# A float32 averaging matmul replaced by two rounded ones behind a GpSimd split, and eight transposes of h put into transpose mode

## The chip, the core and the metric

The kernel runs on one core of one Trainium2 chip. The metric is the device time of one execution in microseconds (us). Three runs of the kernel before gave a median of 4064.27 us (4063.75 to 4064.32). A profile of one further execution gives the rows quoted here.

## The reference, cut to what matters

The input x holds 16 images of 256 channels by 32x32 pixels (1024 tokens), in float32. Each image goes through a transformer block and then a second attention layer:

```python
x_ln = layer_norm(x_flat, g1, beta1)          # mean and variance over the 256 channels of each token
q, k, v = split(x_ln @ w_qkv.T)               # 8 heads of 32
y = x_flat + softmax(q k^T / sqrt(32)) v @ w_proj.T + b_proj
y = y + relu(layer_norm(y, g2, beta2) @ w1.T + b1) @ w2.T + b2
...
f, g, h = wf x + bf, wg x + bg, wh x + bh     # second layer, 32 channels each
x0 = h softmax(f^T g)^T
out = (wv x0 + bv) * gamma + x
```

The change touches the means and variances of the first `layer_norm`, and the transposition of `h`.

## The kernel before, in words

**Layout.** Channels lie on the 128 partitions in two tiles (CT = 2), the 1024 tokens along the free dimension in two chunks of 512 (NCH = 2; chunk n is `columns(n)`). PSUM is used as `maxp` (two banks) and `lin` (three pairs of banks).

**Precision.** Most products are made of float32r operands, each value split into a rounded part HI and the rest LO; three rounded matmuls give one product (`triple`, L561). float32r matmuls show as one record each. Some matmuls keep plain float32 operands and show as two records each: the probabilities with the values (L672, L675), the averaging matmuls (L622, L626) and the transposition of `h` (L784).

**Loop over images.** `image(pl, it)` runs 16 times: once as START, 14 times as LOOP, once as LAST. Its 32 attention steps (two groups of heads, 16 steps each) issue on TensorE four score matmuls (`head_scores`, L650), the product with the values of the step before (`step_pv`, L672 and L675) and, between them, pieces of a hand-written list (`loop_segments`). That list is a ring of uses of two or three PSUM banks: row maxima of coming scores (L614, reduced by VectorE at L1156), output projections (L630, added by VectorE at L1181), and the LayerNorm of the **next** image: `("mean", 0, 0)` in step 3, `("var", 0, 0)` in step 5, `("mean", 0, 1)` in step 7, `("var", 0, 1)` in step 10. The second index 0 means the next image's first LayerNorm (k = 0), 1 the second LayerNorm of the image in hand (k = 1); the last is the chunk. Every engine takes the uses in list order, so a use that is late holds what is behind it in TensorE's queue.

**The next image's LayerNorm.** `first_norm` on GpSimd starts when VectorE has finished the x0 of the image before (L1140, `x0_ready`). `add_inputs` (L476) adds the two channel tiles into `sq[:, 0, 0:512]`; TensorE multiplies by a constant 128x128 matrix `avg` of 1/256 (L622), so that every partition holds the mean; VectorE subtracts it from xc (L1172); ScalarE squares (L848); `add_squares` (L482) adds the two tiles of squares; TensorE averages (L626); VectorE adds epsilon (L1177); ScalarE makes a guess of the reciprocal root (L854, L856); `scale` on GpSimd (L490 to L499) refines it and scales xc; ScalarE rounds into `nrm` HI (`norm_hi`, L862) and VectorE subtracts for LO (`norm_lo`, L1228). GpSimd has 20 instructions an image in all. For the very first image this chain runs alone, as FIRST, with nothing beside it.

**h.** In the second layer h comes out beside f in partitions 96 to 127. ScalarE copies it to SBUF (`h_rows`, L1031), TensorE transposes it in eight pieces of 128 tokens as matmuls with a 32x32 identity (L784, 16 records), ScalarE copies the result (L1035). In TensorE's queue behind h stand the rest of the second layer's maxima (`layer1`) with pieces of the next image's keys, and the next image's values (L580). `vals1` is the second half of those values; it reads `nrm`.

Of the kernel before, what the change touches and what calls it, by code (L numbers as in the profile page):

```python
# [31 lines left out]
F32 = mybir.dt.float32  # L32
F32R = mybir.dt.float32r
# [4 lines left out]
P = 128  # L38
# [42 lines left out]
def attention_layers(nc, x, wqkv, wproj, w1, w2, wfgh, wv, vecs, out):  # L81
# [93 lines left out]
    def uses_up_to(pl, it, use):  # L175

        return pl.uses_before + it * len(LOOP.uses) + pl.uses.index(use) + 1
# [8 lines left out]
    with ExitStack() as ctx:  # L186
        def sb(name, shape, dt=F32):
            return ctx.enter_context(nc.sbuf_tensor(name, shape, dt))

        def sem(name):  # L190
            return ctx.enter_context(nc.semaphore(name))
# [7 lines left out]
        wv_s = sb("wv_s", [3 * DH, C], F32R)  # L199
        vec = sb("vec", [P, V_COLS])  # L200
        bias = sb("bias", [P, B_COLS])
        avg = sb("avg", [P, P])
        ones = sb("ones", [P, DH])
        ident = sb("ident", [P, P])
        three_halves = sb("three_halves", [P, 1])
# [24 lines left out]
        def guess(g, n):  # L230
            return {(0, 0): y[:, 0, 0:CH], (1, 1): y[:, 0, CH:2 * CH]}.get((g, n), sq[:, 0, CH:2 * CH])

        att_copy, x0_recips = den, quot
        x0 = sq[0:DH, :, CH:2 * CH]
        h_rows = sq[NEG:P, 0, :]
# [25 lines left out]
        x_loaded = sem("x_loaded")  # L261
        squared = [sem(f"squared{k}") for k in range(2)]
        log_ready = [sem(f"log_ready{k}") for k in range(2)]
        inputs_added = [sem(f"inputs_added{k}") for k in range(2)]
        squares_added = [sem(f"squares_added{k}") for k in range(2)]
        guess_ready = [sem(f"guess_ready{k}") for k in range(2)]
# [70 lines left out]
        def pair(name):  # L337
            return lin[:, PAIR[name], :, :]
# [4 lines left out]
        def mean_temp(k, n):  # L343

            return sq[:, 0, 0:CH] if k == 0 else sq[:, 0, temps(k, n)]
# [5 lines left out]
        def temps(k, n):  # L351

            return columns(1 if k == 0 else 1 - n)
# [105 lines left out]

        @block.gpsimd  # L460
        def _(pool):
            nc.gpsimd.memset(avg[:, :], 1.0 / C).then_inc(consts_ready, 1)
            nc.gpsimd.memset(ones[:, :], 1.0).then_inc(consts_ready, 1)
            nc.gpsimd.memset(three_halves[:, :], 1.5).then_inc(consts_ready, 1)
            pool.wait_ge(consts_ready, 3)
            nc.gpsimd.memset(ks[NEG:NEG + 1, :, :].bitcast(F32), 1.0).then_inc(ones_ready, 1)
            pool.wait_ge(ones_ready, 1)
            nc.gpsimd.memset(ident[:, :], 0.0).then_inc(consts_zeroed, 1)
            pool.wait_ge(consts_zeroed, 1)
            nc.gpsimd.affine_select(out=ident[:, :], in_=ident[:, :], compare_op=ALU.not_equal, fill=1.0, base=0,  # L470
                                    pattern=[[-1, P]], channel_multiplier=1).then_inc(consts_ready, 1)


            def add_inputs(k, image, n):
                src = norm_source(k)
                nc.gpsimd.tensor_tensor(mean_temp(k, n), src[:, 0, columns(n)], src[:, 1, columns(n)],  # L476
                                        ALU.add).then_inc(inputs_added[k], 1)

            def add_squares(k, image, n):
                a, b = sq[:, 0, temps(k, n)], sq[:, 1, temps(k, n)]  # L480
                pool.wait_ge(squared[k], image * NCH + n + 1)
                nc.gpsimd.tensor_tensor(a, a, b, ALU.add).then_inc(squares_added[k], 1)  # L482

            def scale(image, n):
                a, r = sq[:, 0, temps(0, n)], sq[:, 1, temps(0, n)]
                turn = image * NCH + n
                pool.wait_ge(guess_ready[0], turn + 1)
                nc.gpsimd.tensor_tensor(a, a, r, ALU.mult).then_inc(newton[0], 1)  # L490
                pool.wait_ge(newton[0], turn * 4 + 1)
                nc.gpsimd.tensor_tensor(a, a, r, ALU.mult).then_inc(newton[0], 1)
                pool.wait_ge(newton[0], turn * 4 + 2)
                nc.gpsimd.tensor_tensor(a, a, three_halves[:, 0:1].to_broadcast([P, CH]), ALU.add).then_inc(newton[0], 1)
                pool.wait_ge(newton[0], turn * 4 + 3)
                nc.gpsimd.tensor_tensor(a, a, r, ALU.mult).then_inc(newton[0], 1)
                pool.wait_ge(newton[0], turn * 4 + 4)
                for t in range(CT):
                    last = nc.gpsimd.tensor_tensor(xc[:, t, columns(n)], xc[:, t, columns(n)], a, ALU.mult)  # L499
                last.then_inc(normed[0], 1)  # L500

            def first_norm(pl, it):
                image = image_next(pl, it)
                if pl.previous:
                    pool.wait_ge(x0_ready, it * NCH)
                pool.wait_ge(x_next_loaded, (image + 1) * DMA)
                add_inputs(0, image, 0)
                add_squares(0, image, 0)
                pool.wait_ge(ring_read, uses_up_to(pl, it, ("mean", 0, 0)))
                add_inputs(0, image, 1)  # L510
                scale(image, 0)
                add_squares(0, image, 1)
                scale(image, 1)

            def image(pl, it):
                if pl.more:
                    first_norm(pl, it)
                for n in range(NCH):
                    pool.wait_ge(ring_read, uses_up_to(pl, it, ("proj", n, CT - 1)))
                    add_inputs(1, it, n)  # L520
                    add_squares(1, it, n)

            first_norm(FIRST, 0)
            image(START, 0)
            for it in range(1, IMGS - 1):
                image(LOOP, it)
            image(LAST, IMGS - 1)
# [3 lines left out]
        def _(pe):  # L531
# [53 lines left out]
            def values(half, tiles=range(4)):  # L585
# [3 lines left out]
                if 3 in tiles:  # L589
                    last.then_inc(job_ready, 1)  # L590

            def ring(pl, it, segment, part=0, parts=1):

                uses = pl.segments[segment]
                for use in [uses[i] for i in split_evenly(len(uses), parts, part)]:
# [9 lines left out]
                    if kind == "max":  # L605
                        _, grp, item, n = use
                        j, t = item // KT, item % KT
                        if grp < 2:
                            if item % KT == 0 and n == 0:
                                wait_stacked(pe, image if grp == 0 else it, grp, j)  # L610
                            q, k = qs[0:NEG, G * grp + j, :], ks[0:NEG, G * grp + j, :]
                        else:
                            q, k = f_stack[0:NEG], g_stack[0:NEG]
                        last = pe.matmul(bank, q[:, t * P:t * P + P], k[:, columns(n)], start=True, stop=True)  # L614
                    elif kind == "turn":
                        n = ITEMS if use[1] < 2 else KT
                        pe.wait_ge(max_ready, place_no(pl, it, use[1]))
                        last = pe.transpose(bank[0:n, 0:P], mxc[:, 0:n], ident[:, :])
                    elif kind == "mean":
                        _, k, n = use  # L620
                        pe.wait_ge(inputs_added[k], (image if k == 0 else it) * NCH + n + 1)
                        last = pe.matmul(bank, avg[:, :], mean_temp(k, n), start=True, stop=True)  # L622
                    elif kind == "var":
                        _, k, n = use
                        pe.wait_ge(squares_added[k], (image if k == 0 else it) * NCH + n + 1)
                        last = pe.matmul(bank, avg[:, :], sq[:, 0, temps(k, n)], start=True, stop=True)  # L626
                    elif kind == "out":
                        _, m, n = use
                        pe.wait_ge(x0_split, it)
                        last = pe.matmul(bank, wv_s[:, m * P:m * P + P], x0s[:, columns(n)], start=True, stop=True)  # L630
                    elif kind == "proj":
                        _, n, m = use
                        if m == 0:
                            pe.wait_ge(heads_ready, it * 4 + 3 + n)
                        last = triple(bank, wproj_s, slice(m * P, m * P + P), act, columns(n), range(CT))
                    else:
                        first = 0 if kind == "q0" else C
                        pe.wait_ge(norm_split[0], image * NCH + use[1] + 1)
                        last = triple(bank, wqkv_s, slice(first, first + P), nrm, columns(use[1]), range(CT))
# [58 lines left out]
            def image(pl, it):  # L698
# [82 lines left out]
                pe.wait_ge(h_copied, it + 1)  # L781
                wait_pair(pe, pl, it, "h")
                for k in range(KT):
                    last = pe.matmul(pair("h")[:, 0, k * DH:k * DH + DH], h_rows[:, k * P:k * P + P],  # L784
                                     ident[NEG:P, NEG:P], start=True, stop=True)
                last.then_inc(job_ready, 1)
                pe.wait_ge(fg_stacked, it * 4 + 4)
                if pl.more:
# [593 lines left out]
```

## Time and profile before

| what | value |
|---|---|
| median of 3 runs | 4064.27 us |
| the profiled execution, its own time | 4061.78 us |
| its span | 4059.8 us |
| granted TensorE clock over the span | 0.978 of full |
| busy: TensorE, its weight loads | 95%, 52% |
| busy: VectorE, ScalarE, GpSimd | 62%, 52%, 11% |

The profiled execution lies 2.5 us under the median, and 2.0 us of its time lie outside the span. One image takes 242.8 us from one `add_inputs(0, ...)` to the next. Matmul records overlap, since each shows its own latency, so a busy TensorE of 95% is no measure of how full it is; what a matmul holds the queue for is read from the chain that ended last.

### The profile page before, as it was taken

How to read it: one execution, taken by the hardware profiler on the slowest of the kernel's cores; microseconds unless marked ns; L12 is line 12 of the kernel's file. 1: busy time of each engine (PE TensorE's matmuls, PEld its weight loads, DVE VectorE, ACT ScalarE, POOL GpSimd, SP SyncE). 2: the span in 40 equal slices, each digit the busy share in tenths (PEclk: the TensorE clock that was granted, in tenths of full speed). 3: DMA queues.
4: the chain of work that ended last, by engine and by line, in shares of the span. 5: the costliest groups of instructions: out<-in, count | busy, mean ns of one | idle time of the engine just before them, and what ended most of it. 6: DMA issues, size and time to landing. Idle time of an engine off the chain costs nothing.

```text
span 4059.8 us, 51297 instructions
## 1 busy us (share of the span) xinstructions
PE 3845.4 (95%) x19892; PEld 2112.4 (52%) x19892; DVE 2527.1 (62%) x3730; ACT 2098.9 (52%) x3377; POOL 429.5 (11%) x330
## 2 busy tenths in 40 slices
PE   3899999999999999999999999999999999999987
PEld 3446464464645546464464645546464464645534
DVE  2765766657666565766657666565766657666534
ACT  1254655546465454655546455454655546455463
POOL 2110202001020110201001020110202001020000
PEclk9799999999999999999999999999999999999998
DMA  2211201112020211101112021211101111021100
GB/s 66 61 32 45 50 22 42 32 45 50 22 53 22 63 32 45 50 22 42 32 45 50 22 51 24 63 32 45 50 22 42 32 45 50 22 51 25 52 1 11
DMA packets 55202, 158.54 MB, mean 39 GB/s; under 512 B 14800, under 2 KB 17584, under 8 KB 54960
## 3 DMA queue, kind: packets, MB, share of 16 engines
q1 hardware_dynamic: 54960, 155.26, 14.5%
q8 instruction: 158, 2.59, 0.3%
q14 instruction: 84, 0.69, 0.1%
HBM read 36.91 MB, written 16.78 MB: 13 GB/s over the span
## 4 chain that ended last, share of the span: by engine, by line
PE 81%; DVE 10%; ACT 4%; issue 2%; POOL 1%; DMA 0%; SPq 0%; ACTq 0%; DVEq 0%
PE lin L561 13%; PE lin L672 12%; PE lin L675 10%; PE lin L650 10%; PE maxp L614 10%; PE lin L694 9%; DVE mx L1156 6%; PE lin L614 4%; PE maxp L561 3%; PE lin L813 3%; PE lin L580 2%; ACT pr L902 2%; PE lin L658 2%; DVE sq L1135 1%; PE maxp L622 1%
## 5 line engine op out<-in xcount | busy, mean ns | idle before, releaser
L902 ACT ACTIVATE pr<-lin 128x512 f32<-128x512 f32 x2048 | 1075.3, 602 | 799.9 <-PE lin L650 797.5
L1156 DVE TENSOR_REDUCE mx<-maxp 128x1 f32<-128x512 f32 x1680 | 1103.3, 684 | 516.8 <-PE maxp L614 513.2
L650 PE MATMUL lin<-qs,ks 97*128 97x512 f32 x2048 | 779.9, 428 | 64.5 <-ACT pr L902 59.2
L614 PE MATMUL maxp<-ks,qs 96*128 96x512 f32 x1680 | 731.4, 456 | 36.9 <-DVE mx L1156 29.9
L1156 DVE TENSOR_REDUCE mx<-lin 128x1 f32<-128x512 f32 x624 | 425.0, 681 | 218.2 <-PE lin L614 215.9
L650 PEld LDWEIGHTS lin<-qs,ks 97*128 97x128 f32 x2048 | 383.8, 190 | 331.4 <-ACT pr L902 212.4
L672 PE MATMUL lin<-pr,vals 128*32 128x512 f32 x4096 | 549.1, 608 | 0.0
L675 PE MATMUL lin<-pr,ones 128*32 128x512 f32 x4096 | 539.5, 599 | 0.0
L614 PEld LDWEIGHTS maxp<-ks,qs 96*128 96x128 f32 x1680 | 322.9, 196 | 411.0 <-DVE mx L1156 313.1
L561 PE MATMUL lin<-act,w_s 128*128 128x512 f32 x1536 | 377.6, 400 | 3.4 <-DVE act L1228 3.4
L561 PEld LDWEIGHTS lin<-act,w_s 128*128 128x128 f32 x1536 | 287.9, 188 | 82.0 <-issue 13.1
L694 PE MATMUL lin<-ks,w_s 128*128 128x512 f32 x1024 | 328.4, 402 | 0.0
L675 PEld LDWEIGHTS lin<-pr,ones 128*32 128x32 f32 x4096 | 133.9, 111 | 309.3 <-issue 309.3
L1261 DVE TENSOR_TENSOR qs<-pr,ks 128x1024 fp32r<-128x1024 f32 x128 | 172.6, 1359 | 167.6 <-ACT ks L995 167.6
L614 PE MATMUL lin<-ks,qs 96*128 96x512 f32 x624 | 269.3, 432 | 0.0
L989 ACT ACTIVATE pr<-lin,bias 128x512 f32<-128x512 f32 x256 | 162.1, 685 | 178.9 <-PE lin L561 178.9
L476 POOL TENSOR_TENSOR sq<-y 128x512 f32<-128x512 f32 x32 | 55.7, 1740 | 1644.8 <-DVE y L1192 1644.8
L694 PEld LDWEIGHTS lin<-ks,w_s 128*128 128x128 f32 x1024 | 191.8, 188 | 51.9 <-issue 7.7
L694 PE MATMUL lin<-qs,w_s 128*128 128x512 f32 x512 | 201.9, 394 | 0.0
L614 PEld LDWEIGHTS lin<-ks,qs 96*128 96x128 f32 x624 | 117.9, 189 | 152.6 <-DVE mx L1156 105.6
L476 POOL TENSOR_TENSOR sq<-xc 128x512 f32<-128x512 f32 x32 | 40.8, 1275 | 1295.9 <-DVE sq L1140 1174.7
L910 ACT ACTIVATE pr<-lin 128x1024 f32<-128x1024 f32 x128 | 129.5, 1025 | 81.8 <-PE lin L658 81.7
(145 smaller groups left out, 3936.6 us busy)
## 6 DMA issues: line engine op xcount, KB each, us to landing
qs<-xc SPq DMA_DIRECT2D x192, 128.0 KB, 2.4
ks<-y SPq DMA_DIRECT2D x192, 128.0 KB, 2.4
qs<-act SPq DMA_DIRECT2D x192, 128.0 KB, 2.3
ks<-act SPq DMA_DIRECT2D x192, 128.0 KB, 2.4
xc<-in_x SPq DMA_DIRECT2D x16, 1024.0 KB, 5.0
xin<-in_x SPq DMA_DIRECT2D x16, 1024.0 KB, 7.1
out_y<-y SPq DMA_DIRECT2D x32, 512.0 KB, 2.8
xc<-in_w SPq DMA_DIRECT2D x2, 512.0 KB, 4.6
```

What stands on the lines that cost most here:

```text
L561: last = pe.matmul(dst, w[:, a, t, cols], src[:, b, t, tok], start=i == 0, stop=i == len(products) - 1)
L614: last = pe.matmul(bank, q[:, t * P:t * P + P], k[:, columns(n)], start=True, stop=True)
L650: pe.matmul(score_banks[unit % 3], ks[0:NEG + 1, h, kt * P:kt * P + P], qs[0:NEG + 1, h, columns(n)], start=True, stop=True).then_inc(scor ...
L672: pe.matmul(att_o[j * DH:j * DH + DH, :], vals[:, kt, (G * g + j) * DH:(G * g + j + 1) * DH], probabilities(unit + j), start=kt == 0, stop ...
L675: last = pe.matmul(att_d[j * DH:j * DH + DH, :], ones[:, :], probabilities(unit + j), start=kt == 0, stop=kt == KT - 1)
L694: last = pe.matmul(pair(name)[:, m, :], w2_s[:, a, k, m * P:m * P + P], b[:, k, :], start=k == 0 and i == 0, stop=k == HT - 1 and i == 2)
L813: pe.matmul(att_o[n * DH:n * DH + DH, :], vals1[:, k, :], pr[:, k % 4, n, :], start=k == 0, stop=k == KT - 1)
L902: nc.scalar.activation(probabilities(unit), score_banks[unit % 3], ACT.Exp, scale=SCALE).then_inc(exp_done, 1)
L910: nc.scalar.activation(pr[:, kt % 4, :, :], lin[:, kt % 2, :, :], ACT.Exp).then_inc(exp_done, 1)
L989: nc.scalar.activation(hid32[:, e, :], pair(f"up{n}_{j}")[:, e, :], ACT.Relu, bias=bias[:, B_FFN + 2 * j + e:B_FFN + 2 * j + e + 1]).then_ ...
L1156: V.tensor_reduce(mx[:, n, item:item + 1], bank, AX.X, ALU.max).then_inc(ring_read, 1)
L1261: V.tensor_tensor(hid_lo[:, 2 * j:2 * j + 2, :], pr[:, j, :, :], hid_hi[:, 2 * j:2 * j + 2, :].bitcast(F32), ALU.subtract).then_inc(hid_sp ...
```

## The change

The sum that GpSimd has made, of inputs or of squares, is copied by GpSimd into a float32r tile (`sum_hi`, rounded), and the difference from it goes into a second (`sum_lo`). Both lie in the second half of the columns of `nrm`, which hold nothing at that time. Two float32r matmuls with `avg`, now float32r, accumulate the average in place of one float32 matmul. This is done for k = 0 only; for k = 1 the float32 matmul stays. GpSimd waits on its own semaphore `sum_split` between the steps. Because the two tiles are used again for each sum, `add_inputs(0, image, 1)` now waits until `("var", 0, 0)` has been read by VectorE, where it waited for `("mean", 0, 0)`. At its start `first_norm` also waits until `vals1` is done. The eight matmuls that transpose h become `pe.transpose`.

```diff
-        avg = sb("avg", [P, P])
+        avg = sb("avg", [P, P], F32R)
...
+        sum_hi, sum_lo = nrm[:, HI, 0, CH:2 * CH], nrm[:, LO, 0, CH:2 * CH]
...
+            def split_sum(total, turn, done):
+                pool.wait_ge(sum_split, turn * 2 + 1)
+                nc.gpsimd.tensor_copy(sum_hi, total).then_inc(sum_split, 1)
+                pool.wait_ge(sum_split, turn * 2 + 2)
+                nc.gpsimd.tensor_tensor(sum_lo, total, sum_hi.bitcast(F32), ALU.subtract).then_inc(done, 1)
...
-                                        ALU.add).then_inc(inputs_added[k], 1)
+                                        ALU.add).then_inc(sum_split if k == 0 else inputs_added[k], 1)
+                if k == 0:
+                    split_sum(mean_temp(k, n), image * 4 + 2 * n, inputs_added[0])
...
-                nc.gpsimd.tensor_tensor(a, a, b, ALU.add).then_inc(squares_added[k], 1)
+                nc.gpsimd.tensor_tensor(a, a, b, ALU.add).then_inc(sum_split if k == 0 else squares_added[k], 1)
+                if k == 0:
+                    split_sum(a, image * 4 + 2 * n + 1, squares_added[0])
...
                 if pl.previous:
                     pool.wait_ge(x0_ready, it * NCH)
+                    pool.wait_ge(job_ready, job_done(pl, it - 1, "vals1"))
+                elif pl is START:
+                    pool.wait_ge(job_ready, len(FIRST.jobs))
...
-                pool.wait_ge(ring_read, uses_up_to(pl, it, ("mean", 0, 0)))
+                pool.wait_ge(ring_read, uses_up_to(pl, it, ("var", 0, 0)))
                 add_inputs(0, image, 1)
...
+            def average(bank, k, total):
+                if k == 1:
+                    return pe.matmul(bank, avg[:, :].bitcast(F32), total, start=True, stop=True)
+                pe.matmul(bank, avg[:, :], sum_hi, start=True, stop=False)
+                return pe.matmul(bank, avg[:, :], sum_lo, start=False, stop=True)
...
-                    last = pe.matmul(pair("h")[:, 0, k * DH:k * DH + DH], h_rows[:, k * P:k * P + P],
-                                     ident[NEG:P, NEG:P], start=True, stop=True)
+                    last = pe.transpose(pair("h")[:, 0, k * DH:k * DH + DH], h_rows[:, k * P:k * P + P], ident[NEG:P, NEG:P])
```

## Rows read from the trace of the kernel before

**Rows 1.** The page, chain that ended last: share of the span by engine

```profile
PE 81%; DVE 10%; ACT 4%; issue 2%; POOL 1%; DMA 0%; SPq 0%; ACTq 0%; DVEq 0%
```

**Rows 2.** Chain that ended last, one image (start us, us, what)

```profile
1884.61 0.88 PE maxp L622 x2
...
1891.81 0.49 PE maxp L630
...
1894.59 0.86 PE maxp L626 x2
1895.45 0.46 PE lin L650 x2
...
1903.99 0.86 PE lin L622 x2
...
1917.42 0.86 PE maxp L626 x2
...
2082.46 1.90 PE lin L784 x16
```

**Rows 3.** Timeline of VectorE, same image (start, us, instruction, idle before and releaser)

```profile
1885.51 1.29 DVE L1172 TENSOR_TENSOR xc<-xc,maxp 128x512 f32<-128x512 f32 x2 [0.17 <-PE maxp L622]
...
1895.49 0.69 DVE L1177 TENSOR_SCALAR sq<-maxp 128x512 f32<-128x512 f32 x1
...
1915.08 1.22 DVE L1228 TENSOR_TENSOR nrm<-xc,nrm 128x1024 fp32r<-128x1024 f32 x1
...
1925.97 0.68 DVE L1246 SCALAR_TENSOR_TENSOR sq<-sq,y 128x512 f32<-128x512 f32 x1
...
2084.82 1.98 DVE L1156 TENSOR_REDUCE mx<-maxp 128x1 f32<-128x512 f32 x3 [1.27 <-PE maxp L614]
```

**Rows 4.** Timeline of GpSimd, same image

```profile
1880.65 1.27 POOL L476 TENSOR_TENSOR sq<-xc 128x512 f32<-128x512 f32 x1 [84.34 <-DVE sq L1140]
1889.81 1.29 POOL L482 TENSOR_TENSOR sq<-sq 128x512 f32<-128x512 f32 x1 [7.89 <-ACT sq L848]
...
1898.06 1.28 POOL L490 TENSOR_TENSOR sq<-sq 128x512 f32<-128x512 f32 x1 [5.72 <-ACT sq L856]
...
1900.80 1.04 POOL L494 TENSOR_TENSOR sq<-sq,three_halves 128x512 f32<-128x512 f32 x1
...
1903.28 2.52 POOL L499 TENSOR_TENSOR xc<-xc,sq 128x512 f32<-128x512 f32 x2
1913.59 1.28 POOL L482 TENSOR_TENSOR sq<-sq 128x512 f32<-128x512 f32 x1 [7.79 <-ACT sq L848]
...
1926.11 2.92 POOL L499 TENSOR_TENSOR xc<-xc,sq 128x512 f32<-128x512 f32 x2
```

**Rows 5.** A window behind h (busy by engine, then clock, DMA share, GB/s)

```profile
2087.00:2088.00 1.00, 1.00 (x3) 0.68 (x3) 0.97 (x2) 0.00 (x0) 0.00 (x0) 0.50 0.00 0
```

**Rows 6.** Timeline of TensorE, last image

```profile
4010.65 3.13 PE L784 MATMUL lin<-ident,sq 32*128 32x32 f32 x16 [1.33 <-ACT sq L1031]
...
4024.08 0.37 PE L618 MATMUL maxp<-ident,mxc 128*8 128x128 f32 x1 [1.08 <-DVE mxc L1160]
...
4052.98 1.19 PE L630 MATMUL maxp<-qs,wv_s 96*128 96x512 f32 x2 [9.03 <-DVE qs L1144]
```

**Rows 7.** Timeline of GpSimd, start of the kernel

```profile
1.09 6.92 POOL L466 MEMSET ks<- 1x8192 f32 x1
...
61.15 1.27 POOL L490 TENSOR_TENSOR sq<-sq 128x512 f32<-128x512 f32 x1 [3.04 <-ACT sq L856]
```

**Rows 8.** Chain that ended last, the first image's LayerNorm

```profile
49.53 1.27 POOL sq L476
...
50.94 2.06 PE maxp L622 x2
...
59.06 0.70 DVE sq L1177
```

**Rows 9.** Timeline of ScalarE, same image as rows 2

```profile
1910.52 1.06 ACT L862 CAST nrm<-xc 128x1024 fp32r<-128x1024 f32 x1
```

More of the change, by code:

```diff
@@ L263, in attention_layers @@
         log_ready = [sem(f"log_ready{k}") for k in range(2)]
+        sum_split = sem("sum_split")
         inputs_added = [sem(f"inputs_added{k}") for k in range(2)]
@@ L461, in _ @@
         def _(pool):
-            nc.gpsimd.memset(avg[:, :], 1.0 / C).then_inc(consts_ready, 1)
+            nc.gpsimd.memset(avg[:, :].bitcast(F32), 1.0 / C).then_inc(consts_ready, 1)
             nc.gpsimd.memset(ones[:, :], 1.0).then_inc(consts_ready, 1)
@@ L621, in ring @@
                         pe.wait_ge(inputs_added[k], (image if k == 0 else it) * NCH + n + 1)
-                        last = pe.matmul(bank, avg[:, :], mean_temp(k, n), start=True, stop=True)
+                        last = average(bank, k, mean_temp(k, n))
                     elif kind == "var":
@@ L625, in ring @@
                         pe.wait_ge(squares_added[k], (image if k == 0 else it) * NCH + n + 1)
-                        last = pe.matmul(bank, avg[:, :], sq[:, 0, temps(k, n)], start=True, stop=True)
+                        last = average(bank, k, sq[:, 0, temps(k, n)])
                     elif kind == "out":
```

## The prediction

> **What bounds the kernel now.** I read the chain that ended last first, since all engines work at once and only what lies on that chain costs time. TensorE has 81% of it and VectorE 10% [rows 1], so the first question for every edit is how long it holds TensorE's queue. Next the same chain inside one image [rows 2]: each float32 averaging matmul, two records, holds the queue for 0.86 to 0.88 us, while two float32r matmuls with as many columns hold it for 0.46. The transposition of h stands on the chain with 1.90 us for 16 records. Then VectorE's timeline, to see which of these pieces something else limits. At the mean of chunk 0 VectorE had waited only 0.17 us when the mean came, and the chain goes on through the matmul behind its reads [rows 3, 2]: there VectorE is nearly the bound. Behind h it sat idle for 1.27 us until the first row-maximum matmul had ended [rows 3]: h is what it waits for. Last GpSimd, which is idle most of the time but whose results have due times: the reader should compare the end of each of its sums with the moment at which TensorE takes that average up [rows 4, 2]. Behind h the granted clock is 0.50, the 1.2 GHz level, for a while [rows 5]; VectorE is busy 0.97 of that window, so little of it reaches the chain.
>
> **The change part by part.**
>
> *Averages, TensorE side.* One float32 matmul becomes two float32r ones: 0.86 minus 0.46 is 0.40 us less queue time, four times an image. There are 15 such images in steady state (START and 14 LOOP; LAST has none) and one set in FIRST. In the means and variances in steps 5, 7 and 10 TensorE is the bound and the 0.40 comes through, unless GpSimd is late. In step 3 only the 0.17 us of VectorE's wait can [rows 3]. Without waits: 0.17 + 3 x 0.40 = 1.37 us an image.
>
> *Averages, GpSimd side.* Each sum gains a copy, a subtraction and two semaphore steps. A two-input operation of this size takes 1.28 [rows 4], and I charge the subtraction that. From one dependent operation to the one after the next is 1898.06 to 1900.80, 2.74 us with two of 1.28 and 1.29 in it, so a step costs 0.09. The rounding copy has no row. Below it lies a memset, which reads nothing: 6.92 us for 8192 columns is 0.43 for 512 [rows 7]. Above it lies the addition with a broadcast constant, 1.04, and at worst the two-input 1.28 [rows 4]. A copy reads one stream, which is between nothing and the broadcast case, and neither is nearer, so I take the middle, 0.75. One split is then S = 0.09 + 0.75 + 0.09 + 1.28 = 2.21 us; from GpSimd's end to TensorE's start there are 0.14 more (50.80 to 50.94) [rows 8].
>
> The Trainium skill ("GPSIMD Engine Reference", § 4.1 Engine selection) puts one-input operations there at roughly line rate; at its 1.2 GHz that makes an estimate of 0.43 us for the copy, and with it the sum below would be 6.1 us lower. No row here shows a copy.
>
> Now the due times [rows 4, 2]. The mean of step 3: sum ends 1881.92, average taken up 1884.61, slack 1884.61 - 1881.92 - 0.14 = 2.55 us, more than S, hidden by 0.34. The variance of step 5: 1891.10 to 1894.59, slack 3.35, hidden. The mean of step 7: its addition now waits until VectorE has read the variance, 1896.18 [rows 3], so it is ready at 1896.18 + 0.09 + 1.28 + 2.21 + 0.14 = 1899.90, and is due at 1903.99: hidden. The variance of step 10: 1914.87 to 1917.42, slack 2.41, 0.20 more than S. But VectorE runs L1228 from 1915.08 to 1916.30, with two SBUF inputs [rows 3], in the middle of this split. What that does to GpSimd is seen where L1246 (0.68 us, two SBUF inputs) lies over the pair of scaling operations: 2.92 us against 2.52 in the other chunk [rows 3, 4], so 0.40 lost for 0.68 of overlap, and for 1.22 us 0.72. The variance of step 10 is then late by 2.21 + 0.72 - 2.41 = 0.52 us, and TensorE waits with all scores behind it in the queue.
>
> An image so gives 1.37 - 0.52 = 0.85 us, times 15: **12.8 us less**.
>
> *The moved wait.* Behind the later `add_inputs` on GpSimd stands `scale` of chunk 0. It began at 1898.06; now not before 1899.90 less the 0.14, 1.7 us later, and ends at 1907.5 where it ended at 1905.80 [rows 4]. ScalarE takes it up at 1910.52 [rows 9], so 3 us of cover remain and it costs nothing; without them ScalarE would hold up the exponentials behind it. The added wait for `vals1` costs nothing, because x0, for which GpSimd already waits, is computed from exponentials that TensorE issues after `vals1`. No DMA moves, and neither SP's nor GpSimd's queue issues one differently.
>
> *FIRST.* Here nothing hides GpSimd. At the low clock the float32 pair takes 2.06 us [rows 8] and two float32r matmuls 1.19 [rows 6], so TensorE gives back 0.87. Three of the four sums stand alone in the chain: 3 x (2.21 - 0.87) = 4.0. The fourth, the mean of chunk 1, ran beside other work; now `scale` can begin only at 59.76 + 0.09 + 1.27 + 2.21 = 63.33, not at 61.15 [rows 8, 7]: 2.2 more. Together **6.2 us more**, once.
>
> *h.* The transposes that exist already, of the maxima, show one record each [rows 6] where h shows two; so 8 records are left of 16. At 1.90/16 = 0.119 us a record that is 0.95 less, and VectorE's 1.27 us of idling takes all of it in. After that the row maxima are next on the path. In the last image, at the low clock, it is half of 3.13 [rows 6], 1.5. 15 x 0.95 + 1.5 = **15.8 us less**.
>
> **Sum:** -12.8 + 6.2 - 15.8 = -22.4 us. Against the profiled execution's 4061.78 that makes 4039.4; the median of the runs shown lies 2.5 above it, so I forecast 4042 us.
>
> **The rivals.**
>
> *A: everything is hidden.* The copy costs its lower end 0.43 (S = 1.89) and L1228 does not disturb it. Then -20.6 + (4 x 1.89 - 2.64 = 4.9) - 15.8 = -31.5: 4033 us. For it: most of the copy would lie under L1228, and a one-input operation may suffer less. Against it: the 0.40 us lost in rows 4. Chance 0.15.
>
> *B: GpSimd is slower than TensorE's due times; slower in all.* The price is one mechanism: above S = 2.55 both the mean of step 3 and the variance of step 10 stall TensorE in each image, and FIRST grows by 4 us for each us of S. The total is 15 x (2 S - 2.55 - 1.69 - 1.37) + 4 S - 2.64 - 15.8 = 34 S - 102.6 (1.69 is the slack 2.41 less 0.72). It turns at S = 3.02, a copy of 1.56 us. If rounding makes the copy as dear as the pair of scaling operations, 2.52 [rows 4], S is 3.98, the variance of step 5 is late by 0.63 as well, and the sum is 15 x (1.43 + 0.63 + 2.29 - 1.37) + 13.3 - 15.8 = +42: 4106 us. Against it: no GpSimd operation of this size alone takes over 1.29. Chance 0.11. With a copy of 1.28 the same line gives -9.4, 4055 us; this lies in my forecast's own spread.
>
> *C: the clock.* TensorE's clock already stands at 0.50 behind h [rows 5], after the stretch of 32-column matmuls. If transposes bring it down sooner, inside the transposition, a record costs 3.13/16 = 0.196 [rows 6], eight cost 1.57, and the gain is 0.33 instead of 0.95: 9.3 us less gain, 4051 us. Against it: the stretch becomes shorter, not longer. The Trainium skill ("TensorE: Matmul & The Clock Gate", Part 4: PE-mode transpose) says that transpose mode does not count as activity for the clock in the way that matmuls do, which speaks for it. Chance 0.12.
>
> *D: transposes are quicker than half.* If a quarter of 1.90 is left, 0.48, 1.42 would be saved, of which VectorE can take 1.27 [rows 3]: 0.32 x 15 = 4.8 more, 4037 us. For it no row speaks, since no float32 transpose of 128 stationary columns is in the trace. The Trainium skill's page "TensorE: Matmul & The Clock Gate", § Terms, calls transpose mode four times faster for float32. Chance 0.07.
>
> **How the numbers follow.** My forecast, with the copy between 0.6 and 1.28, has 0.45; A 0.15, B 0.11, C 0.12, D 0.07; 0.10 is left for what I don't list. The range takes in A and C and a dear copy together with part of C: 4031 to 4062, which leaves out B and the rest. About 0.2%, 8 us, is what a measurement of this kernel can tell from no change. Faster by more than that: forecast, A, C and D nearly whole, 0.80. Within it: a dear copy together with C, 0.09. Slower: B and half of the rest, 0.11.
>
> **What would show it.** Right, if the two-matmul averages hold the chain for 0.46 us; if 8 records of h take 0.95; if GpSimd shows a copy near 0.75 and a subtraction near 1.28, the latter longer in the split before step 10; if TensorE idles about 0.5 us before the variance of step 10, released by GpSimd, and not before the mean of step 3; if VectorE's idle time behind h falls from 1.27 to about 0.3; and if the first scores of image 0 start some 6 us later. Wrong, if GpSimd releases TensorE at step 3 (B), if the records of h lengthen at a clock of 0.50 (C), or if the time per image falls by other than 1.8 us from 242.8.

## The result and the profile after

The change makes the kernel faster by much less than forecast: 4056.31 us median of 20 runs (4050.99 to 4061.70) against 4065.65 us for the kernel before, run in turn with it, a ratio of 0.9976 (0.9970 to 0.9982). Between the medians lie 9.3 us where 22.4 were forecast. The median lies inside the stated range of 4031 to 4062, but the gain is less than half of the forecast. The profiled execution took 4056.24 us with a span of 4054.2, 5.6 less than the span before.

First the page's chain that ended last. Against [rows 1] TensorE has 3 points less, VectorE 3 more, and GpSimd 2 instead of 1:

```profile
PE 78%; DVE 13%; ACT 4%; issue 2%; POOL 2%; DMA 0%; SPq 0%; ACTq 0%; DVEq 0%
```

GpSimd's timeline at the place that [rows 2] to [rows 4] show, with the copy (L478) and the subtraction (L480) behind each sum:

```profile
1877.80 1.27 POOL L484 TENSOR_TENSOR sq<-xc 128x512 f32<-128x512 f32 x1 [83.37 <-DVE sq L1161]
1879.13 0.61 POOL L478 CAST nrm<-sq 128x512 fp32r<-128x512 f32 x1
1879.82 1.27 POOL L480 TENSOR_TENSOR nrm<-sq,nrm 128x512 fp32r<-128x512 f32 x1
...
1911.68 1.28 POOL L492 TENSOR_TENSOR sq<-sq 128x512 f32<-128x512 f32 x1 [5.97 <-ACT sq L869]
1913.03 0.61 POOL L478 CAST nrm<-sq 128x512 fp32r<-128x512 f32 x1
1913.72 2.13 POOL L480 TENSOR_TENSOR nrm<-sq,nrm 128x512 fp32r<-128x512 f32 x1
```

The copy takes 0.61 us, the subtraction 1.27, and in the split ahead of step 10 it takes 2.13. VectorE's timeline shows what lies beside that one:

```profile
1913.16 1.56 DVE L1249 TENSOR_TENSOR nrm<-xc,nrm 128x1024 fp32r<-128x1024 f32 x1
1914.64 0.68 DVE L1177 TENSOR_REDUCE mx<-maxp 128x1 f32<-128x512 f32 x1
```

Both lose: VectorE's instruction takes 1.56 where it took 1.22 [rows 3]. It starts while GpSimd's copy still runs (to 1913.64). TensorE's timeline there and at h, and the line of h in the chain that ended last, beside [rows 2]:

```profile
1914.99 0.50 PE L636 MATMUL maxp<-ks,qs 96*128 96x512 f32 x1
1915.99 0.47 PE L611 MATMUL maxp<-nrm,avg 128*128 128x512 f32 x1 [0.50 <-DVE mx L1177]
1916.31 0.40 PE L612 MATMUL maxp<-nrm,avg 128*128 128x512 f32 x1
...
2080.74 0.68 PE L806 MATMUL lin<-ident,sq 32*128 32x32 f32 x8
2081.44 1.01 PE L636 MATMUL maxp<-ks,qs 96*128 96x512 f32 x2
...
2080.80 0.62 PE lin L806 x8
```

The idle 0.50 us is put down to VectorE. But what the average needs of VectorE is its PSUM bank, and the row maximum that reads this bank was done at 1915.32 (1914.64 above). GpSimd's subtraction ended last, at 1915.85, and TensorE started 0.14 later, the distance seen in [rows 8]; these 0.14 to 0.15 us stand there in every image of the loop. At h eight records take 0.62 us on the chain, 0.08 each, a third of the 1.90 before and not the half that was forecast.

**Where the time went.** I cut each image into stretches between first starts of the same instruction: first x0 (L1140 before, L1161 after), first copy of the sums (L916, L937), first L1267/L1288 (y2), h, the last turn behind h, next x0. (L1267 adds the feed-forward sum, y2; a turn is VectorE's instruction that takes over the transposed row maxima, L1167 before and L1188 after.) I count the 14 images of the loop by the x0 that starts each; the timelines above lie in the seventh. Two kinds of a stretch turn up, with and without a few microseconds at a granted clock of 0.50 in it:

| stretch | before, full clock | before, with low clock | after, full clock | after, with low clock |
|---|---|---|---|---|
| x0 to sums copy | 30.07 | 31.74 (one image) | 29.37 | 30.84 to 31.03 |
| sums copy to y2 | 142.06 to 142.18 | 143.73 | 142.42 to 142.51 | 144.05 to 144.20 |
| y2 to h | 31.58 | - | 31.58 | - |
| h to last turn | 12.06 (one image) | 12.33 to 12.93 | 10.83 | 11.70 to 11.94 |
| last turn to x0 | 26.62 | - | 26.63 | - |

An image of the changed kernel with no low clock anywhere takes 240.83 to 240.91 us (three of the 14). The usual image before, with a low clock behind h alone, took 242.77: 1.9 less, where 1.80 was forecast. With the full clock on both sides it is 1.6 less (0.70 and 1.23 gained, 0.3 lost). But the mean over the 14 periods fell from 243.59 to 242.93, 0.66. The rest is the clock. The windows of the seventh and the eighth image of the changed kernel at about the same instructions (columns as in [rows 5]), and TensorE's timeline in the first:

```profile
1877.00:1878.00 1.00, 0.49 (x1) 0.19 (x1) 0.97 (x3) 0.55 (x2) 0.20 (x1) 1.00 0.00 0
1878.00:1879.00 1.00, 0.63 (x3) 0.34 (x3) 1.00 (x3) 1.00 (x2) 1.00 (x1) 1.00 0.00 0
1879.00:1880.00 1.00, 1.00 (x6) 0.35 (x9) 1.00 (x2) 0.97 (x3) 0.86 (x3) 0.66 0.00 0
1880.00:1881.00 1.00, 1.00 (x8) 0.20 (x4) 0.70 (x2) 0.83 (x1) 1.00 (x1) 0.50 0.00 0
...
2120.00:2121.00 1.00, 0.77 (x3) 0.19 (x1) 0.97 (x2) 0.70 (x2) 0.00 (x0) 1.00 0.00 0
2121.00:2122.00 1.00, 0.23 (x1) 0.23 (x2) 1.00 (x3) 0.85 (x1) 0.81 (x1) 1.00 0.00 0
2122.00:2123.00 1.00, 1.00 (x7) 0.41 (x10) 1.00 (x3) 1.00 (x3) 0.94 (x2) 1.00 0.05 16
2123.00:2124.00 1.00, 1.00 (x12) 0.26 (x8) 1.00 (x2) 0.98 (x2) 0.92 (x2) 1.00 0.00 0
```

```profile
1878.37 0.50 PE L636 MATMUL maxp<-ks,qs 96*128 96x512 f32 x1 [0.82 <-DVE mx L1177]
...
1879.41 1.94 PE L694 MATMUL lin<-pr,vals 128*32 128x512 f32 x8
```

In both TensorE idles (busy 0.49 and 0.63; 0.77 and 0.23), waiting for row maxima that VectorE takes late, behind the four reciprocals and two products of x0 that it has to make in steps 1 and 2. In the first the clock then drops to 0.50, just under 16 matmuls with probabilities that are on the path (the first eight take 1.94 us, where eight at the full clock take 1.06); in the second it doesn't. Counted over the 14 periods, with the place where the low clock falls:

| kernel (trace) | behind x0 | between head groups | behind h | mean period |
|---|---|---|---|---|
| before | 1 | 5 | 13 | 243.59 |
| before, second trace | 2 | 6 | 14 | 244.33 |
| changed | 10 | 3 | 8 | 242.93 |
| changed, second trace | 9 | 4 | 12 | 243.33 |

Behind h a low clock cost an image before 0.3 us in 9 of 13 cases (12.33 against 12.06), since VectorE is the bound there, and 0.9 in the other four, which have one between the head groups too; now it costs 0.9 to 1.1. Behind x0 it costs 1.65. The change made the first rarer and the second frequent. Summed over the 14 images of the first pair of traces, h to last turn gives 15.5 us less, x0 to sums copy 4.7 more (about 9.8 less by the averages, 14.9 more by nine further low clocks), sums copy to y2 1.4 more and the rest 0.2 more: 9.3 less in all.

### The profile page after: what moved, and what is told of

It reads as the page before. It is cut to its first block, busy times and chain, and to the rows that moved or that the text cites. A ratio compares the mean times of both kernels' runs of the same rounds, so it can differ in the third digit from the quotient of the medians.

```text
span 4054.2 us, 51170 instructions
## 1 busy us (share of the span) xinstructions
PE 3812.6 (94%) x19764; PEld 2088.7 (52%) x19764; DVE 2525.6 (62%) x3730; ACT 2096.6 (52%) x3377; POOL 562.6 (14%) x458
## 4 chain that ended last, share of the span: by engine, by line
PE 78%; DVE 13%; ACT 4%; issue 2%; POOL 2%; DMA 0%; SPq 0%; ACTq 0%; DVEq 0%
PE lin L576 13%; PE lin L694 11%; PE lin L697 10%; PE maxp L636 9%; PE lin L672 9%; PE lin L716 9%; DVE mx L1177 7%; PE maxp L576 3%; PE lin L636 3%; PE lin L834 3%; PE lin L595 2%; ACT pr L923 2%; PE lin L680 2%; DVE sq L1156 1%; PE maxp L610 1%
## 5 line engine op out<-in xcount | busy, mean ns | idle before, releaser
L923 ACT ACTIVATE pr<-lin 128x512 f32<-128x512 f32 x2048 | 1075.0, 602 | 800.4 <-PE lin L672 797.8
L672 PE MATMUL lin<-qs,ks 97*128 97x512 f32 x2048 | 755.2, 415 | 65.3 <-ACT pr L923 59.3
```

The source lines that it names most:

```text
L672: pe.matmul(score_banks[unit % 3], ks[0:NEG + 1, h, kt * P:kt * P + P], qs[0:NEG + 1, h, columns(n)], start=True, stop=True).then_inc(scor ...
L923: nc.scalar.activation(probabilities(unit), score_banks[unit % 3], ACT.Exp, scale=SCALE).then_inc(exp_done, 1)
```

## The experiments

Ratios are against the kernel before, run in turn with each; in the first four runs its median was 4075.0 us, in the next four 4070.1, in the last four 4066.6. The kernel before run against itself gave 0.9987 (0.9978 to 0.9997), with medians 7.5 us apart: an interval that leaves out 1 although nothing was changed. So one or two tenths of a per cent between two kernels say little, and I rely on the stretches, which repeat within 0.15 us.

**1. h alone.** Edit to the kernel before:

```diff
-                    last = pe.matmul(pair("h")[:, 0, k * DH:k * DH + DH], h_rows[:, k * P:k * P + P],
-                                     ident[NEG:P, NEG:P], start=True, stop=True)
+                    last = pe.transpose(pair("h")[:, 0, k * DH:k * DH + DH], h_rows[:, k * P:k * P + P], ident[NEG:P, NEG:P])
```

> The kernel before with only h transposed in transpose mode; the averages stay float32. Theory 1 (the low-clock stretch that stood cheaply behind h in each image moves to the second step of the next image, where it costs 1.6 us): the stretch from h to the reading of the last turn shrinks by 1.5 us where no low clock falls in it and by 0.6 where one does; in about half of the images the stretch from x0 to the first copy of the sums grows from 30.07 by 1.6; in all -5 to -15 us. Rival (the low clock behind x0 comes from the shorter averages or the GpSimd waits): h alone gives -20 to -24 us and the stretch from x0 stays 30.07 in nearly all images.

Measured: 0.9995 (0.9972 to 1.0019). The single runs fall into two groups, six from 4046 to 4062 us at a granted clock of 0.974 to 0.979 and six from 4085 to 4090 at 0.967 to 0.970; the trace (4085.55 us) is one of the second. In it the stretch behind h is 10.82 or 11.77 to 11.97, as theory 1 has it, and the low clock falls behind x0 in 12 of 14 images and between the head groups in 12. From image 5 on every image has all three, and all ten take 245.72 to 245.81 us. VectorE's first x0 instruction of three images in a row:

```profile
2126.77 0.68 DVE L1139 TENSOR_TENSOR sq<-sq 32x512 f32<-32x512 f32 x1
...
2372.54 0.68 DVE L1139 TENSOR_TENSOR sq<-sq 32x512 f32<-32x512 f32 x1
...
2618.30 0.68 DVE L1139 TENSOR_TENSOR sq<-sq 32x512 f32<-32x512 f32 x1
```

245.77 and 245.76 us apart: the pattern reproduces itself. The rival fell, since the averages are untouched here and the low clock is behind x0 all the same. The sum that I expected (-5 to -15) was too good: the medians differ by 1.1 us, though the shorter six runs show that the saving can come through.

**2. The split alone.** The change with h left as it was.

> The change with h left as float32 matmuls. Theory 1: the low clock stays behind h in each image, the stretch from x0 to the first copy of the sums is 29.4 us instead of 30.07 in nearly all images, the one behind it grows by 0.3, the first image costs 4 to 6 us: in all -6 to 0 us. Rival (the averages draw the low clock to the steps behind x0): most images show 31.0 us there and the kernel is 5 to 20 us slower than before.

Measured: 0.9976 (0.9967 to 0.9985); 13 of 14 images have the low clock behind h, 3 behind x0. Without it x0 to sums copy is 29.37 (0.70 less), sums copy to y2 142.47 (0.31 more). Theory 1 holds: the averages do not draw the low clock behind x0 in more than a few images.

**3 and 4. Both kernels once more,** for second traces.

> The changed kernel once more, for a second trace. Theory 1 (where the low clock falls depends on where the image stands in time, not on the instructions): the same three places, another distribution over the images, and 0 to 12 us between single runs; the stretches without a low clock keep their lengths within 0.1 us. Rival (it is fixed by the program): the same images as in the first trace show it.

> The kernel before once more, for a second trace. Theory 1: a low clock behind h in all 15 images, behind x0 in few (0 to 4), the step between the head groups in 4 to 8; time within 5 us of before. Rival (the first trace of before was a lucky one): behind x0 in 7 or more images.

Measured: 0.9961 (0.9950 to 0.9973) and the 0.9987 above. The counts are in the table; the full-clock lengths are the same to 0.05 us, except y2 to h, which is up to 0.14 longer in both (31.59 to 31.71), but the low clock falls elsewhere: behind x0 in images 2, 3, 5, 6, 7, 9, 10, 11, 13 and 14 in the first trace of the changed kernel, in 1, 2, 3, 5, 6, 9, 10, 13 and 14 in the second. It is not fixed by the program. In the kernel before, two images of the second trace stay low for longer behind h, 14.06 and 14.09 us to the last turn. Before against before missed by more than the 5 us that I allowed (7.5).

**5. TensorE kept busy behind x0.** Edit to the changed kernel, for row maxima:

```diff
-                        last = pe.matmul(bank, q[:, t * P:t * P + P], k[:, columns(n)], start=True, stop=True)
+                        for _ in range(2 if pl.previous and segment in (1, 2) else 1):
+                            last = pe.matmul(bank, q[:, t * P:t * P + P], k[:, columns(n)], start=True, stop=True)
```

> The changed kernel with each row-maximum matmul of steps 1 and 2 issued twice (7 more an image, same operands, same bank), where TensorE idles while VectorE takes reciprocals. Theory 1 (that idling lets the clock fall behind x0): no low clock within 6 us behind x0 in any image; the stretch from x0 to the first copy of the sums is 29.4 to 29.7 us in all, against 29.4 or 31.0; with the other places unchanged -5 to -12 us against the change as it stands. Rival (the low clock behind x0 has another cause, the shorter averages or the duplicates are too few): 31.0 us in half of the images as before, and 0 to +4 us.

Measured: 0.9961 (0.9947 to 0.9976). x0 to sums copy is 29.35 to 29.38 in all 14 images, with no low clock there. The windows about the place where the clock fell above (x0 starts 1.1 us later here):

```profile
1878.00:1879.00 1.00, 1.00 (x6) 0.72 (x4) 0.97 (x3) 0.60 (x2) 0.08 (x1) 1.00 0.00 0
1879.00:1880.00 1.00, 0.79 (x4) 0.30 (x2) 1.00 (x3) 1.00 (x2) 1.00 (x1) 1.00 0.00 0
1880.00:1881.00 1.00, 1.00 (x11) 0.37 (x13) 1.00 (x3) 1.00 (x3) 0.86 (x3) 1.00 0.00 0
```

TensorE is busy 1.00 and 0.79 where it was 0.49 and 0.63. So that idling is what the low clock behind x0 needs: in this run and the four others with the duplicates (6, 7, 9, 11) none of 70 images has one there. The price: the stretch ahead of x0 grew from 26.63 to 27.14, as the duplicates of step 1 hold up the path (run 9 has none in step 1 and keeps 26.62), and the low clock fell 5 times between the head groups, 11 times behind h. The mean period is 242.83, against 242.93 and 243.33, so most of the gain behind x0 was spent again.

**6 and 7. The other two places.** Run 6 adds three-fold score matmuls in step 16 to run 5 (shown, arguments cut), run 7 doubled maxima around h to run 6:

```diff
-                pe.matmul(score_banks[unit % 3], ...).then_inc(scores_ready, 1)
+                for _ in range(3 if g * STEPS + s == STEPS and j < 3 else 1):
+                    last = pe.matmul(score_banks[unit % 3], ...)
+                last.then_inc(scores_ready, 1)
```

> As the run before, and the first three score matmuls of step 16 issued three times each (6 more an image), where TensorE waits for ScalarE. Theory 1: the low clock 107 to 109 us behind x0 goes as well, the stretch from the first copy of the sums to y2 is 142.4 to 142.7 us in all images against 142.4 or 144.1. Rival: it stays in a quarter of the images or more, or the duplicates hold the scores up by as much as they save.

> As the run before, and six row-maximum matmuls around the transposition of h issued twice. Theory 1: no low clock behind h either, h to the last turn 10.8 to 11.3 us in all images; a period of 241.0 to 241.7 us without exception, 25 to 35 us less than the kernel before. Rival: the row maxima behind h come later by 0.2 us each and the stretch stays at 11.7.

Measured: 0.9971 (0.9958 to 0.9983) and 1.0065 (1.0050 to 1.0080). Both failed. The low clock stayed between the groups in 5 of 14 images, then in all 14; the stretch from sums copy to y2 grew by 0.9 (143.38 at full clock), and in run 7 y2 to h by 0.9 too. The duplicates stood on the path, and the idling between the groups was not filled: in front of a low clock TensorE is as idle in run 6 (first two lines) as in the changed kernel (last two).

```profile
1744.00:1745.00 1.00, 0.36 (x2) 0.00 (x0) 0.76 (x2) 0.94 (x3) 0.00 (x0) 1.00 0.00 0
1745.00:1746.00 1.00, 0.07 (x1) 0.07 (x1) 0.66 (x2) 1.00 (x3) 0.00 (x0) 1.00 0.00 0
...
1736.00:1737.00 1.00, 0.47 (x3) 0.04 (x1) 0.77 (x2) 0.94 (x3) 0.00 (x0) 1.00 0.00 0
1737.00:1738.00 1.00, 0.00 (x0) 0.00 (x0) 0.65 (x2) 1.00 (x3) 0.00 (x0) 1.00 0.00 0
```

Whether it can be filled was not tried further.

**8. The collision ahead of step 10.** VectorE's L1249 goes from step 10 to step 11:

```diff
-    NEXT_NORM = {10: [("lo", 0, 0)], 14: [("lo", 0, 1)]}
+    NEXT_NORM = {11: [("lo", 0, 0)], 14: [("lo", 0, 1)]}
```

(and stands ahead of the quotient there).

> The changed kernel with VectorE's L1249 (the rest part of the first chunk's norm) put into step 11 from step 10, out of the split before the variance of step 10. Theory: the subtraction L480 takes 1.28 us instead of 2.13 there, TensorE no longer waits 0.5 us before that average, and the stretch from the first copy of the sums to y2 shrinks from 142.45 to 141.8 us where no low clock falls. Rival (the split is late anyway, or VectorE was the one that held TensorE up): 142.2 to 142.5.

Measured: 0.9944 (0.9930 to 0.9959), 4047.1 us. Sums copy to y2 is 141.74 to 141.81 at full clock, 0.66 less. GpSimd's and TensorE's timelines:

```profile
1909.91 1.28 POOL L480 TENSOR_TENSOR nrm<-sq,nrm 128x512 fp32r<-128x512 f32 x1
```

```profile
1911.53 0.40 PE L611 MATMUL maxp<-nrm,avg 128*128 128x512 f32 x1
1911.77 0.40 PE L612 MATMUL maxp<-nrm,avg 128*128 128x512 f32 x1
```

The subtraction takes 1.28 again (1.26 to 1.29 in all of its 64 executions), is done 0.34 us ahead of the average, and TensorE does not idle; VectorE's L1249 is back at 1.22. The move also takes L1249 out of VectorE's way in step 10, so by itself it does not say which engine TensorE had waited for. That it was GpSimd is read from the end times in the first trace (1915.85 against 1915.32).

**9 to 12. Combinations,** all with L1249 in step 11: duplicates in step 2 alone; a second pair of tiles for the sums, with the wait of before on the mean; both; and the second with h as matmuls.

```diff
-        sum_hi, sum_lo = nrm[:, HI, 0, CH:2 * CH], nrm[:, LO, 0, CH:2 * CH]
+        def sums(n):
+            return nrm[:, HI, n, CH:2 * CH], nrm[:, LO, n, CH:2 * CH]
...
-                pool.wait_ge(ring_read, uses_up_to(pl, it, ("var", 0, 0)))
+                pool.wait_ge(ring_read, uses_up_to(pl, it, ("mean", 0, 0)))
```

> The changed kernel with L1249 moved to step 11 (as in the run before) and the four row-maximum matmuls of step 2 alone issued twice. Theory 1: the low clock behind x0 is gone or rare, the stretch from the last turn to x0 costs 0.3 us at most (26.9), the split gain of 0.66 stays: a mean period of 241.3 to 242.0 us, 4035 to 4044 us. Rival (four duplicates don't suffice): 31.0 us behind x0 in half of the images, time as with the moved instruction alone.

> The changed kernel with L1249 moved to step 11 and a second pair of tiles for the rounded sums, so that the inputs of chunk 1 are added after the first mean has been read, as before the change. Theory: nothing in the steady images (lengths without a low clock within 0.05 us), about 2 us less in the first image. Rival (the moved wait also costs in each image, by ScalarE's work that comes later): 0.2 us or more off the stretch from the first copy of the sums to y2, 3 us or more in all.

> The three together: L1249 in step 11, two pairs of tiles, four duplicates in step 2. Theory 1: the sum of the parts, 4033 to 4042 us. Rival (the places of the low clock change with every length, so parts don't add): no less than the moved instruction with the second pair.

> The second of these kernels with h left as float32 matmuls. Theory 1 (a cheap low stretch behind h keeps the dear place behind x0 free of one): the length behind h is 12.33 in nearly all images, the stretch behind x0 29.4 in most; mean period 242.0 to 242.6, so within 6 us of the kernel with h in transpose mode although h itself is 1.5 us an image slower. Rival (h in transpose mode is worth its 1.5 us an image whatever the clock does): 15 to 22 us slower than with it.

| run | median us | ratio | behind x0 | between groups | behind h | mean period |
|---|---|---|---|---|---|---|
| 9 | 4046.13 | 0.9951 (0.9938 to 0.9963) | 0 | 14 | 6 | 242.29 |
| 10 | 4044.68 | 0.9949 (0.9936 to 0.9961) | 11 | 2 | 6 | 242.21 |
| 11 | 4040.95 | 0.9940 (0.9928 to 0.9953) | 0 | 14 | 8 | 242.42 |
| 12 | 4046.28 | 0.9950 (0.9937 to 0.9964) | 0 | 2 | 14 | 242.38 |

Run 9: four duplicates keep the clock up behind x0 and cost nothing ahead of it (26.62), but in all 14 images the low clock falls between the head groups instead, for 1.6 us; the period missed what was expected. Run 10: steady lengths as in run 8 (29.38, 141.77, 10.82), so the moved wait is free there, as forecast; the first sums copy comes 0.8 us earlier than in run 8, and 2.0 earlier in run 11 than in run 9, where about 2 were expected. Run 12 against run 10 is the clearest: with h as matmuls the stretch behind h is 1.5 us longer on average (12.81 against 11.30), the one behind x0 1.3 shorter (29.37 in all 14 images against a mean of 30.66), and the periods differ by 0.17. With h in transpose mode the median is 1.6 us of 4045 lower, which is inside the spread of either. One part of what I expected of run 12 missed: 12.33 behind h stands in only 5 of its 14 images, 12.9 to 13.3 in the others. Run 11 has the lowest median of all, but its lead over 9, 10 and 12 lies within their intervals.

## Why the prediction was wrong

- **The step that failed** is the one on the clock. The prediction found a low clock behind h of which "little of it reaches the chain", and from there on gave the clock no term in the sum, as if it would stay where it was when h became shorter; h was to give its full 0.95 us an image. In the kernel before, the low clock behind h was indeed cheap. But it went along with a high clock in the dear places. With h in transpose mode the low clock falls behind x0 in 10 and 9 of 14 images instead of 1 and 2. In the profiled pair that is 9 images more at 1.65, 14.9 us given back. The other runs agree: without duplicates, kernels with h in transpose mode show it there in 9 to 12 of 14 images (five traces), kernels with h as matmuls in 0 to 3 (four traces). Rival C had the right resource and the wrong place: it put the loss inside the transposition, where none was (0.62 us for the eight records above), and so it gave no step for the loss in the next image.
- **h at full clock** was undersized: 8 records at 0.08 instead of 0.119, so 1.28 less for h, as much as VectorE's idle time of 1.27, which is the case of rival D. At full clock on both sides the stretch behind h shrank by 1.23; with a low clock on both sides by 0.6 to 1.0; and by 1.50 where the low clock went away. Over the 14 images of the trace that makes 15.5 us, where 14 times 0.95 is 13.3. The Trainium skill ("TensorE: Matmul & The Clock Gate", § Terms) has transpose mode at four times the speed for float32. The trace shows 1.90 to 0.62 us, a factor of three.
- **Averages:** the forecast of 0.85 us an image in steady state came to 0.40: x0 to sums copy lost 0.70 instead of 0.97, and sums copy to y2 grew by 0.3 instead of 0.1. Of the first, the starts of ScalarE's exponentials (L902, L923) in two full-clock images show 0.14 behind step 3, where 0.17 was forecast; the two averages behind it each bring 0.40, of which 0.09 and 0.14 are lost again to other waits. In step 10 the mechanism was right, and two readings were off. GpSimd's release came 0.66 late where 0.52 was forecast, although the whole split, 2.89 us from the end of the sum, was shorter than the 2.93 that were charged. The difference is the due time: 1917.42 is where the chain passes to the average, but TensorE had started it at 1917.26, as its timeline before shows:

```profile
1917.26 1.02 PE L626 MATMUL maxp<-sq,avg 128*128 128x512 f32 x2
```

  The price of the collision was read too low, too: L1246 and the scaling overlap from 1926.11 to 1926.65 [rows 3, 4], 0.54 us and not 0.68, which makes 0.90 for 1.22 us and not 0.72; the trace has 0.86. A cheaper copy made up for it. VectorE's own 0.34 had not been charged. The other three averages were never late, as forecast. The Trainium skill ("GPSIMD Engine Reference", § 1 Specifications) says that GpSimd shares its SBUF interfaces with VectorE, and names instructions with two SBUF inputs as ones that contend. The trace agrees, with 2.13 us against 1.27.
- **The copy:** 0.61 us against 0.75, within the bounds; rival B is gone.
- **FIRST:** from the first sum's start to the end of the second scaling 34.7 us before and 40.1 after, 5.4 more, against 6.2. A split without a collision takes 2.02 us and not 2.21, and four of them make most of that difference.
- **The moved wait:** free in steady state (run 10), as forecast.

What stays open: what decides at which of the three places the clock falls. Idling ahead of it is needed (run 5) and isn't enough (the two images above), and the same program places it otherwise in the next run. My reading is that it hangs on where the image stands in time; no run shows this. Nor does a run separate what h in transpose mode changes, its length or its mode: none makes h short without the mode, or leaves the mode and makes up the time. That one place empties and another fills was seen in runs 9, 11 and 12 but was not derived.

## What to carry to other kernels

Where the clock drops in a stretch that something else bounds, look up every other stretch of the loop in which TensorE idles before dense work, and price a drop there too: a saving elsewhere can move it. Compare lengths of stretches image by image, sorted by whether a low clock falls in them; a mean or a single total mixes two kinds. And a GpSimd step that must meet a due time needs the VectorE instructions with two SBUF inputs beside it counted, on both engines.

## What the runs showed of the hardware

A float32 transpose of a 32x128 tile in transpose mode holds TensorE's queue for 0.08 us, the float32 matmul with the identity for 0.24 (two records of 0.119). GpSimd copies 128x512 float32 into float32r in 0.61 us, and subtracts in 1.27, in 2.13 beside a VectorE instruction with two SBUF inputs, which itself takes 1.56 instead of 1.22. TensorE idling for only 0.82 us in one piece, busy 0.49 and 0.63 of two windows of 1 us, came ahead of a drop of the granted clock to 0.50; with that idling filled no drop came there in 70 images. I had not expected a loop to settle on its own worst case: ten images of 245.8 us in a row with three low-clock stretches each, while another run of the same program was 39 us shorter in all.
